# Attention units from the first block of queries up, operands loaded per block, masks in two halves, and matmuls on constants until the first scores

**Trace summary.** The page is one execution under the profiler, slowest core; times in us unless marked ns, Lnnn a source line. Parts: engine busy times, 40 slices in busy tenths (PEclk is TensorE's granted clock), DMA queues, the critical chain, the costliest instruction groups (busy, mean ns, idle before and its releaser), DMA issues. The chain is left out here.

```text
span 880.7 us, 16804 instructions
## 1 busy us (share of the span) xinstructions
PE 691.7 (79%) x6365; PEld 342.2 (39%) x6399; DVE 588.4 (67%) x1133; ACT 431.2 (49%) x934; POOL 240.1 (27%) x327
## 2 busy tenths in 40 slices
PE   3857999778295579999999999999988863549991
PEld 2425579777251112222223222323334431126761
DVE  5595844333566988889889888788865328863432
ACT  2341415444162048789788888877766630001220
POOL 2472346777367600000000000000101000034742
PEclk9885899999797569899999999999999965668996
DMA  5001506555336900300000000001000104001404
GB/s 184 1 12 41 163 25 168 156 153 143 111 108 118 124 12 2 101 3 5 3 5 17 16 6 6 6 4 32 8 7 6 61 13 143 1 15 59 148 28 158
DMA packets 34961, 52.24 MB, mean 59 GB/s; under 512 B 8433, under 2 KB 16561, under 8 KB 34882
## 3 DMA queue, kind: packets, MB, share of 16 engines
q1 hardware_dynamic: 26914, 36.60, 13.5%
q0 software_dynamic: 6816, 12.47, 7.4%
q10 hardware_dynamic: 1152, 2.10, 0.6%
HBM read 39.90 MB, written 13.34 MB: 60 GB/s over the span
## 5 line engine op out<-in xcount | busy, mean ns | idle before, releaser
L1661 ACT ACTIVATE probs<-st 128x512 f32<-128x512 f32 (+3 forms) x640 | 306.1, 532 | 132.7 <-PE st L1487 111.5
L1588 DVE TENSOR_REDUCE chunk_max<-max 128x2 f32<-128x1024 f32 x192 | 224.3, 1217 | 21.7 <-PE max L1448 20.3
L1506 PE MATMUL o_acc<-probs,v_all 128*9 128x256 f32 (+3 forms) x2816 | 178.0, 342 | 6.3 <-ACT xc_s L1653 4.5
L1448 PE MATMUL max<-kop,qop 48*128 48x512 bf16 (+3 forms) x576 | 103.7, 378 | 29.3 <-DVE chunk_max L1588 19.0
L1487 PE MATMUL st<-qop,kop 51*128 51x512 bf16 (+3 forms) x576 | 104.9, 361 | 10.7 <-ACT probs L1661 7.2
L1690 POOL CAST max_parts<-neg_max 128x16 bf16<-128x16 f32 x16 | 3.2, 203 | 335.6 <-DVE neg_max L1599 335.6
L1506 PEld LDWEIGHTS o_acc<-probs,v_all 128*9 128x9 f32 x2816 | 46.8, 90 | 88.0 <-issue 43.6
L1883 ACT ACTIVATE act_g<-g_ps 128x320 f32<-128x320 f32 x32 | 14.0, 437 | 114.2 <-PE u_ps L1845 114.2
L1487 PEld LDWEIGHTS st<-qop,kop 51*128 51x128 bf16 x576 | 28.1, 93 | 103.0 <-ACT probs L1661 93.8
L1448 PEld LDWEIGHTS max<-kop,qop 48*128 48x128 bf16 x576 | 26.8, 96 | 92.1 <-DVE chunk_max L1588 46.7
L820 PE MATMUL hid<-x_slots,w 128*128 128x128 f32 x312 | 43.2, 283 | 15.4 <-issue 15.4
(11 more groups left out here) (319 smaller groups left out, 1049.3 us busy)
## 6 DMA issues: line engine op xcount, KB each, us to landing
w<-in_wx SPq DMA_DIRECT2D x39, 258.0 KB, 3.0
qk_parts<-parts_sb SPq DMA_DIRECT2D x8, 384.0 KB, 2.5
w_all<-in_wx SPq DMA_DIRECT2D x8, 320.0 KB, 4.7
qop<-qk_parts POOLq DMA_DIRECT2D x36, 64.0 KB, 7.3
h_rows<-hn SPq DMA_DIRECT2D x8, 256.0 KB, 2.3
xc_s<-y_two SPq DMA_DIRECT2D x8, 256.0 KB, 5.4
y_second<-y_two ACTq DMA_DIRECT2D x8, 256.0 KB, 5.9
y_two<-in_zeros SPq DMA_DIRECT2D x1, 2048.0 KB, 9.5
```

Of the source, the lines that this page charges most:

```text
L1448: last = pe.matmul(bank[:, a, k * width:(k + 1) * width], S.qop[rows(a), 2 * i + p, blk(4 * g + r, 128)], S.kop[rows(a), 2 * i + p, TB * c ...
L1506: last = pe.matmul(o_ps[32 * j:32 * j + VW, start:stop], S.v_all[:, tile, QUAD * i + j, :], probs[:, s % NPROBS, j, start:stop], start=(fi ...
L1588: dve.tensor_reduce(own[:, r, 2 + c, p, :], bank[:, :, :], AX.X, ALU.max).then_inc(chunk_done, 1)
L1661: act.activation(probs[:, s % NPROBS, j, off:TB], st_ps[n % 3][:, off:TB], ACT.Exp, scale=DK ** -0.5).then_inc(st_free, 1)
```

**Old kernel.**

- median of 3 runs: 883.77 us (880.94 to 885.63)
- the profiled execution: 882.54 us, span 880.7 us
- PE busy: 691.7 us (79%)
- DVE busy: 588.4 us (67%)
- ACT busy: 431.2 us (49%)
- POOL busy: 240.1 us (27%)

**Computes.**

```
def attention(x):                       # x: (2048, 128), 16 heads of 8
    q, k, v = x @ Wq.T + bq, x @ Wk.T + bk, x @ Wv.T + bv
    scores = q_h @ k_h.T / sqrt(8)      # per head, 2048 x 2048
    scores = where(causal, scores, -1e9)
    return softmax(scores) @ v_h
x = x + ga * attention(layernorm(x) * (1 + ca) + sa)
h = layernorm(x) * (1 + cb) + sb        # then the router and the experts
...
```

**Modification.** Units run from block 0 to block 3. The placing by matmuls goes; each block of both operands, for all heads, is loaded from DRAM by 12 transfers: block 0 by SyncE and block 1 by ScalarE in the projection stage, blocks 2 and 3 by GpSimd after the maxima of units 3 and 5. The causal mask is added by two matmuls of 256 columns on 64 rows for each bank in place of one of 512 columns on 128 rows. PE runs two matmuls on constants after each chunk of maxima ahead of the first scores, and 12 ahead of the projections. The last block's sums, now those of block 3, stay in SBUF as those of block 0 did; they get four buffers.

```diff
+def load_ops(eng, S, A, b):
+    eng.wait_ge(S.parts_out[b % 2], 32 * (b // 2 + 1))
+    for a in range(2):
+        at, heads = HEAD_B * a, slice(a, H, 2)
+        for count, row in ((3, 0), (2, 24), (1, 40)):
+            rows = slice(at + row, at + row + DK * count)
+            src = A["qk_parts"][1, 0:count, :, heads, blk(b)].rearrange("s d h t -> (s d) h t")
+            eng.dma_start(S.kop[rows, :, blk(b)], src).then_inc(S.ops_in[b], 16)
+            src = A["qk_parts"][0, 3 - count, :, heads, blk(b)].unsqueeze(0).to_broadcast([count, DK, NPAIR, TB])
+            eng.dma_start(S.qop[rows, :, blk(b)], src).then_inc(S.ops_in[b], 16)
...
 # stage_qkv, sync, after the two stores of block b
+                if b == 0:
+                    sp.wait_ge(S.k_ones, NQ)
+                    load_ops(sp, S, A, 0)
 # stage_qkv, tensor
-            turn(0)
-            turn(1)
-            project(0)
...
-            place(3)
+            pe.wait_ge(S.causal_in, 32)
+            pe.wait_ge(S.y_in[0], 32)
+            for _ in range(12):
+                pe.matmul(busy_ps[:, :], S.causal_t[:, 1, 0, :], S.causal_t[:, 1, :, :].rearrange("p r k -> p (r k)"), start=True, stop=True)
+            for b in range(NB):
+                turn(b)
+                project(b)
 # stage_qkv, scalar (shifts and first parts; the copies of placed operands go)
+            for b in range(NB):
+                shift(b)
                 first_parts(b)
-                place(b - 1)
-            place(NB - 1)
+            act.wait_ge(S.k_ones, NQ)
+            load_ops(act, S, A, 1)
...
-UNITS = [(i, g) for g in reversed(range(NB)) for i in range(NQ)]
+UNITS = [(i, g) for g in range(NB) for i in range(NQ)]
...
 # stage_attention, tensor
+            def mask(banks, which):
+                for c in range(2):
+                    for a in range(2):
+                        h = half_rows(a)
+                        last = pe.matmul(banks[a].rearrange("p (r k) -> p r k", r=4)[:, :, blk(c, 64)], which[h, c, :], same[h, :, h],
+                                         start=False, stop=(c == 1))
+                        if c == 1:
+                            yield last
...
-                    for a in range(2):
-                        last = pe.matmul(bank[:, a, :], later[:, 0, :], same.rearrange("p r k -> p (r k)"), start=False, stop=True)
+                    for last in mask([bank[:, a, :] for a in range(2)], later_key):
+                        pass
...
+            def keep_busy(count):
+                for _ in range(count):
+                    pe.matmul(st_ps[2][:, :], same[:, 0, :], same.rearrange("p r k -> p (r k)"), start=True, stop=True)
...
+                if m == 0:
+                    for n in range(to_1):
+                        chunks(n, n + 1)
+                        keep_busy(2)
+                    at = to_1
...
 # stage_attention, gpsimd (load_rows and its 54 transfers go)
-            for i in range(1, NQ):
-                load_rows(i)
             for u in range(NU):
                 split_max(u)
+                if u in (NQ - 1, NQ + 1):
+                    load_ops(pool, S, A, 2 + u // NQ)
```

More of the change, by code:

```diff
@@ L253, in _ @@
             sp.dma_start(S.bvB[:, :], A["bv"].to_broadcast([128, D])).then_inc(S.qkv_in, 16)
-            sp.dma_start(S.pick[:, :, :, :, :], A["pick"]).then_inc(S.qkv_in, 16)
-            sp.dma_start(S.one_col[:, :], A["one_col"]).then_inc(S.qkv_in, 16)
             sp.dma_start(S.causal_t[:, :, :, :], A["causal_t"]).then_inc(S.causal_in, 16)
@@ L968, in scatter @@
                                         None).then_inc(y_out[t % 3], 16)
-            pool.wait_ge(S.qkv_in, 64)
+            pool.wait_ge(S.qkv_in, 32)
             pool.tensor_tensor(S.wqkv[:, 2, :], S.wqkv[:, 2, :], S.gate_rows[:, 3, :], ALU.mult).then_inc(S.v_gated, 1)
@@ L1001, in stage_qkv @@
         ps = lambda n: ctx.enter_context(nc.psum_tensor(n, [128, TB], F32))
-        wqkv, bvB, pick, one_col = S.wqkv, S.bvB, S.pick, S.one_col
+        wqkv, bvB = S.wqkv, S.bvB
         rest = sb("qk_rest", [128, 2, 2, TB])
@@ L1007, in stage_qkv @@
         v_ps = [ps("v0"), ps("v1")]
-        pick_ps = [ps("pick0"), ps("pick1")]
+        busy_ps = ps("busy")
         sem = S.sem
@@ L1012, in stage_qkv @@
             sem("qk_mm"), sem("part1"), sem("rest_done"), sem("part2"), sem("part3"))
-        picked, placed = sem("picked"), sem("placed")
         v_mm, v_done = sem("v_mm"), sem("v_done")
@@ L1081, in _ @@
             load_y(act, 1)
-            act.wait_ge(S.k_ones, NQ)
             def shift(b):
@@ L1087, in shift @@
                                scale=S.mod[:, 6 + CA:7 + CA]).then_inc(S.h_ready, 1)
[L1089 to L1099, removed]
             def first_parts(b):
@@ L1106, in first_parts @@
                         act.wait_ge(S.parts_out[b % 2], 32 * (b // 2))
-                        act.wait_ge(picked, 4 * (b - 1))
                     act.activation(parts[:, b % 2, j, 0, :], qk_ps[j][:, :], ACT.Identity,
                                    bias=S.cols[:, BQ + j:BQ + j + 1]).then_inc(part1, 1)
[L1111 to L1118, removed]
+            for b in range(NB):
+                shift(b)
                 first_parts(b)
-                place(b - 1)
-            place(NB - 1)
+            act.wait_ge(S.k_ones, NQ)
+            load_ops(act, S, A, 1)
         @block.vector
@@ L1171, in later_parts @@
                         pool.wait_ge(S.parts_out[b % 2], 32 * (b // 2))
-                        pool.wait_ge(picked, 4 * (b - 1))
                     pool.tensor_copy(parts[:, b % 2, j, 1, :], rest[:, b % 2, j, :]).then_inc(part2, 1)
@@ L1217, with sums_at @@
 TURN_AT = {u: n for n, u in TURNS.items()}
-UNIT_TURNS = {2 * FIRST_STEP[_u + 1] + 2: _u for _u in range(NU - NQ, NU - 1)}
+def sums_at(u):
+    return u % 2 if u < NU - NQ else u - (NU - NQ)
 def chunk_columns(n):
@@ L1228, in interleave @@
 def interleave():
-    seen, mask, tail, move, round_trip = 0.06, 0.55, 0.17, 0.1, 6.0
+    seen, mask, tail, move, round_trip = 0.06, 0.3, 0.17, 0.1, 6.0
     taken, drawn, given, used = [None] * NCH, [None] * (QUAD * NS), [None] * (2 * NS), [None] * (HALVES * NS)
@@ L1241, in interleave @@
     n, m, h = 0, 0, 0
-    slots, slot, late = [], [0, 0, 0], []
+    slots, slot, late, unit_turns = [], [0, 0, 0], [], {}
     while n <= NCH or m < 2 * NS or h < HALVES * NS:
@@ L1312, in interleave @@
                         dve = begun + 9.5
+            k = NU - NQ + len(unit_turns)
+            if n > NCH and k < NU - 1 and copied[k] is not None and pe > copied[k] + 0.3 and m not in late:
+                unit_turns[m] = k
             slots.append((max(slot[0], slots[-1][2] if slots else 0), h, max(n, slot[2])))
@@ L1322, in interleave @@
     order = sorted([(rows[u] - round_trip, 0, u) for u in range(NU)] + ends)
-    return slots, [(kind, u) for _, kind, u in order], late
+    for k in range(NU - NQ + len(unit_turns), NU - 1):
+        unit_turns[2 * NS + k] = k
+    return slots, [(kind, u) for _, kind, u in order], late, unit_turns
 def early(eng, value):
@@ L1339, in stage_attention @@
         num, den = S.sd, S.hT[0]
-        o_sb = S.xc[:, 0:2 * TB].rearrange("p (a t) -> p a t", a=2)
+        o_sb = S.xc[:, :].rearrange("p (a t) -> p a t", a=NQ)
         chunk_max = sb("chunk_max", [128, 2, 4, NB + 1, 2, 2])
         causal_t, wr1 = S.causal_t, S.wr1
-        later, same = causal_t[:, 0, :, :], causal_t[:, 1, :, :]
+        later_key, later_query, same = causal_t[:, 0, 0:2, :], causal_t[:, 0, 2:4, :], causal_t[:, 1, :, :]
         neg_max = sb("neg_max", [128, 2, 4, 2, 2])
@@ L1357, in stage_attention @@
         o_zeroed = sem("o_zeroed")
-        ops_in = [None] + [sem(f"ops_in{i}") for i in range(1, NQ)]
         scores_ready, chunk_done = sem("scores_ready"), sem("chunk_done")
@@ L1372, in unit_sums @@
             return bank.rearrange("p (t j c) -> p t j c", t=4, c=VW)
-        slots, dma_order, late = interleave()
+        slots, dma_order, late, unit_turns = interleave()
         @block.sync
@@ L1391, in store @@
                 for j in range(QUAD):
-                    sp.dma_start(A["attn_sums"][QUAD * i + j, :, blk(g)], o_sb[32 * j:32 * j + VW, u % 2, :]).then_inc(o_out[u % 2], 16)
+                    sp.dma_start(A["attn_sums"][QUAD * i + j, :, blk(g)], o_sb[32 * j:32 * j + VW, sums_at(u), :]).then_inc(o_out[u % 2], 16)
             def sums(u):
@@ L1403, in _ @@
                     max_rows(u)
-                elif UNITS[u][1]:
+                elif UNITS[u][1] < NB - 1:
                     store(u)
@@ L1410, in _ @@
                                      A["zeros"].unsqueeze(1).to_broadcast([128, 2 * NTILE, D])).then_inc(S.dram_init, 16)
-            for g in reversed(range(NB)):
-                sp.wait_ge(S.hn_ready, 4 * NB - g)
+            for g in range(NB):
+                sp.wait_ge(S.hn_ready, 3 * NB + g + 1)
                 sp.dma_start(A["h_rows1"].rearrange("(p t) d -> p t d", t=NTILE)[:, blk(g, 4), :],
```

(89 more changed lines are left out.)

**Effect.** The kernel now needs 3.8% more time.

The changed kernel took 916.78 us in the median (912.76 to 920.98), against 883.85 us for the kernel before in the same comparison: 1.0376 times as long (95% interval 1.0322 to 1.0431). The profiled execution, the slowest of the four (920.98 us), has a span of 919.0 us, 38.3 us more than the span before; the medians differ by 32.9 us.

What follows compares the result with a forecast made beforehand. PE was taken to limit the middle of attention (93.09 us busy of 100), DVE's maxima the fill; -30 + 8 - 12 - 4 + 8 is about -30 us, so 853 us, range 836 to 872.

Steps and rivals of the forecast that it cites:

- the start of attention: End of projections: block 0 comes through DRAM, about 12 us of load, placing leaves 11.7 us of PE; nothing won or lost.
- the fill: Time before the first score: first unit needs 6 chunks of maxima instead of 30; about 30 us come off.
- (8 - 12 - 4 + 8): Terms after the fill, in us: maxima no longer hidden +8, masks -12, constants on PE -4, delayed row shifts and short units +8.
- Later loads delay some row shifts, and short units pipeline worse: In attention: later block loads delay some row shifts and short units pipeline worse; together 8 us lost.
- The maxima that the fill no longer hides: In attention: 24 chunks of maxima must run beside scores and products, where PE has little room; perhaps 8 us lost.
- the masks give 12 back: Causal masks in attention: 256 columns for 512, two halves side by side; PE saves 10 to 14 us, summed as 12.
- Constants on PE keep the clock up: Matmuls on constants fill PE's gaps and keep its clock up: a few us, summed as 4 us saved.
- The way to the other side: Block 0's load 12 us late, first eight short units each wait some 4 us, masks gain nothing: about 893 us; slower 0.06.

**Why the prediction was wrong.**

The prediction was 853 us; the kernel took 916.78 us, slower by 33 us than before. **The main cause is the load of the first operands through DRAM in the projection stage, by the queues of SyncE and ScalarE.** With block 0 placed by matmuls again, and block 1 loaded by GpSimd's queue in place of ScalarE's, the kernel took 890.26 us, 26.5 us less, with the first maxima at 277.3 us of the span where the changed kernel had them at 300.9 and the kernel before at 271.4. In parts, the forecast had nothing for the start of attention, 30 us less for the fill and, summed up (8 - 12 - 4 + 8), nothing for the rest of attention; the profiled executions show 29.5 us more, 27.4 less and 37.0 more.

- *"Block 0 must come through DRAM, but nothing is won or lost at the start of attention."* This is the step that failed: a term put at 0 measured 29.5 us. About 12 us of load, costed by its bytes, were set against the 11.7 us of PE that the placing had taken, and the queues were left out. The 12 transfers sat in SyncE's queue ahead of the stores of blocks 1 to 3; ScalarE waited 25.03 us for the store of block 1 before it could overwrite that block's buffer, and ScalarE's own 12 loads of block 1, which the end of the stage waits for, were issued only until 298.5 us. And the loads were slow themselves: moved to ScalarE's queue, so that the stores were free, block 0 still let the first maxima begin only at 294.4 us, and the kernel took 909.22 us. Whether the way by DRAM or only these two queues are at fault stays open, since no run loaded block 0 by GpSimd's queue. With block 0 placed, GpSimd issued its 12 loads of block 1 in 8.5 us (259.30 to 267.81), where SyncE had taken 17.8 us for those of block 0 (251.99 to 269.78).
- *"About 30 us come off before the first score."* Right: from the first maxima to the first exponential it took 17.8 us where it had taken 45.2, or 27.4 us less. The late start took all of it: the first exponential came at 318.7 us, and before at 316.6.
- *"Later loads delay some row shifts, and short units pipeline worse: 8 us."* Named rightly, and a little too small for the row shifts alone: that of one unit stood behind 2 MB of zeros in SyncE's queue and beside the loads of block 2 (PE waited 14.4 us), another beside the loads of block 3 (8.3 us). With the zeros moved behind a later unit alone the kernel took 910.76 us, 6.0 us less than the changed kernel; with the loads spread over ten units as well, 906.46 us, 10.3 us less. What the short units cost was not separated.
- *"The maxima that the fill no longer hides cost perhaps 8 us, and the masks give 12 back."* The masks did shrink: the busy time of their matmuls is 14.0 + 12.8 us for all 256, against 16.4 + 16.2 us for the 96 of 128 that the trace before has. But running the maxima beside the scores costs more than PE's time for them. Units of a larger block need their maxima before their first score, and at each change to one ScalarE stands still while DVE works. In the kernel with block 0 placed, the zeros later and the loads spread, ScalarE waits 8.0, 11.9 and 10.4 us at the three changes, with PE at 0.50 or 0.53 of its clock in windows of full work that follow. This was not in the sum, and is the second step that failed. In that kernel ScalarE's waits for scores, from shortly after its first exponential on, were 95.0 us, against 80.0 before.
- *"Constants on PE keep the clock up: 4 us."* From 310 to 320 us, where the fill ends, the granted clock was 1.00, where it had been 0.50. Whether the constants made that, and what it gave, no run shows; over the whole span the clock was lower, 0.853 against 0.878.
- *The way to the other side* named a load that lands 12 us late and short units that wait behind loads, for 893 us. It named the right places, and the size of its first half was less than half of the 29.5 us by which the maxima were late. With the other terms of the forecast's own sum it comes to about 902 us and not 893 (-30 + 8 + 12 + 32 - 4).

With block 0 placed, the zeros later and the loads spread, the kernel took 879.95 us, 0.9952 times the time of before (0.9928 to 0.9977). So the order from block 0 up, with the halved masks and the matmuls on constants, is worth about 4 us once its operands arrive in time, and not 30: even with the start and the waits for row shifts mended the forecast of 853 us is missed by 27 us. In that kernel the fill is 24.7 us shorter than before, and the rest of attention 18.2 us longer. That the changes of block are what pays the fill back is read from ScalarE's waits there, and no run takes the order back alone. What the masks, the constants and the order are each worth was not separated.

**What to carry to other kernels.**

A load that replaces a computation is costed by the queue it enters, not by its bytes alone: ask what stands behind it in that queue, whose buffer that frees, and whether the stage's end waits for its issue. When the order of work is turned round, the wait at the start can come back at every step to larger work; sum the waits for the first piece of each size, not only of the first. Small transfers that a round trip waits for should not share a queue and a moment with bulk ones whose data is needed much later.

**What the runs showed of the hardware.**

The loads issued by SyncE took up to 4.01 us of issue each while the DMA engines were mostly idle; GpSimd issued those of block 3, the same 12 shapes, in 0.55 to 0.93 us each, and the engines were nearly full. Two windows of the changed kernel, the first in SyncE's loads, the second in GpSimd's:

```profile
264.00:268.00 4.00, 0.00 (x0) 0.00 (x0) 0.00 (x0) 0.00 (x0) 0.00 (x0) 0.50 0.28 68
...
384.00:392.00 8.00, 7.42 (x117) 2.69 (x113) 5.96 (x7) 6.62 (x14) 7.86 (x14) 1.00 0.90 156
```

A share of 0.28 at 68 GB/s against 0.90 at 156 GB/s. Of the second, GpSimd's queue has 0.69 of the share and 0.72 of the 1.25 MB; the rest is SyncE's. The Trainium skill, "DMA: Bandwidth & Descriptors", section "Why a DMA increments its semaphore by 16 and not by 1", says that a transfer is spread over the largest number of engines, up to 16, that divides the slowest dimension of both its sides. By that page of the Trainium skill the four `qop` loads of a block whose source begins with a broadcast dimension of 3 or 2 would run on 3 or 2 engines, an estimate. The share of 0.28 agrees with few engines at work on SyncE's queue, and so does the semaphore that counts the landings of its 12 loads: it rises in 108 steps in the trace, where that of GpSimd's 12 loads rises in 192, 16 for each. But that page of the Trainium skill gives this rule for both kinds of queue, so it does not by itself say why GpSimd's loads filled more engines, and no run here changed the shape alone.

Moving the loads from SyncE's to ScalarE's queue did not make them land soon: issued from 257.7 us, they let the first maxima start at 294.4. The same page of the Trainium skill, section "Issuing engines are not separate DMA queues", says that transfers of all engines run on the same 16 DMA engines and only the issue is saved; the trace agrees in that the stores were freed and the load was not.

At the changes to a larger block PE's granted clock fell to its lower level. In the kernel with block 0 placed, the zeros later and the loads spread, PE was busy 1.82 us of 4 from 416 us and 1.00 of 4 from 420 us, with the clock at 0.76 and 0.50 (0.50 is 1.2 GHz). From 428 us it was busy all of 4 us at 0.53, and from 432 us all of 4 us at 1.00, which is 2.4 GHz. The change at 544 us shows the same: 1.82 us of 4 at 0.55, and full work from 552 us at 0.50.
